# One transformer block on one core: fp32 products in two 64-column halves, and other places for steps of GpSimd and VectorE

**Trace summary.** How to read it: one execution, slowest core, us unless ns; L and a number is a source line. 1 busy time by engine, 2 the same in 40 slices (tenths; PEclk the granted TensorE clock), 3 DMA queues, 4 the chain that set the end, 5 groups by cost and what they waited for, 6 DMA issues and landing times.

```text
span 482.3 us, 14412 instructions
## 1 busy us (share of the span) xinstructions
PE 408.6 (85%) x6007; PEld 251.8 (52%) x6007; DVE 316.8 (66%) x719; ACT 254.1 (53%) x445; POOL 123.9 (26%) x159
## 2 busy tenths in 40 slices
PE   3448999777999899989999899999998999878662
PEld 2214665455546555665557555765465636635432
DVE  2758776856963998387855896489639744620835
ACT  1211366564666566655685458556665646665220
POOL 7624002502251233313240424032512200220210
PEclk9955599999999999998999999999999989999957
DMA  6165614141314241323214231414132300100000
GB/s 200 43 170 135 202 57 111 62 124 50 113 48 116 78 112 45 103 64 107 73 62 118 67 110 50 127 46 111 55 112 63 105 24 3 49 14 14 23 0 22
DMA packets 26043, 38.45 MB, mean 80 GB/s; under 512 B 5794, under 2 KB 20714, under 8 KB 23690
## 3 DMA queue, kind: packets, MB, share of 16 engines
q1 hardware_dynamic: 25978, 37.53, 26.9%
HBM read 26.35 MB, written 8.65 MB: 73 GB/s over the span
## 4 chain that ended last, share of the span: by engine, by line
PE 49%; DVE 21%; issue 11%; DMA 7%; ACT 4%; POOL 4%; SPq 3%; POOLq 0%; DVEq 0%; ACTq 0%
PE s_bank L447 10%; DVE negmax L778 8%; PE o_bank L498 8%; PE t_bank L480 6%; PE d_bank L554 5%; PE d_bank L547 4%; PE a_bank L518 3%; DVE count L845 3%; DVE xn L794 2%; POOL whole L1045 2%; PE a_bank L467 2%; PE s_bank L453 2%; DVE rot_s L814 2%; PE t_bank L485 2%; DMA den<-o_raw 1%
## 5 line engine op out<-in xcount | busy, mean ns | idle before, releaser
L778 DVE TENSOR_REDUCE negmax<-s_bank 128x1 f32<-128x448 f32 (+7 forms) x368 | 193.1, 564 | 94.9 <-PE s_bank L453 93.5
L664 ACT ACTIVATE probs<-t_bank 128x512 f32<-128x512 f32 x288 | 166.2, 596 | 109.9 <-PE t_bank L485 105.8
L447 PE MATMUL s_bank<-kf,qf 72*64 72x448 bf16 (+7 forms) x1024 | 125.4, 311 | 15.8 <-DVE negmax L778 12.3
L480 PE MATMUL t_bank<-qf,kf 74*64 74x512 bf16 (+7 forms) x1024 | 112.8, 290 | 6.5 <-ACT probs L664 3.5
L447 PEld LDWEIGHTS s_bank<-kf,qf 72*64 72x64 bf16 x1024 | 49.2, 113 | 77.9 <-DVE negmax L778 51.2
L498 PE MATMUL o_bank<-probs,v 128*32 128x512 f32 (+7 forms) x1024 | 77.7, 423 | 0.0
L453 PE MATMUL s_bank<-causal,identb 128*64 128x64 bf16 x1024 | 74.7, 200 | 0.0
L485 PE MATMUL t_bank<-causal_t,identb 128*64 128x64 bf16 x1024 | 64.2, 194 | 0.0
L480 PEld LDWEIGHTS t_bank<-qf,kf 74*64 74x64 bf16 x1024 | 40.4, 111 | 27.7 <-ACT probs L664 9.1
L485 PEld LDWEIGHTS t_bank<-causal_t,identb 128*64 128x64 bf16 x1024 | 47.3, 110 | 9.8
L453 PEld LDWEIGHTS s_bank<-causal,identb 128*64 128x64 bf16 x1024 | 48.8, 115 | 0.2
(11 more groups left out here) (106 smaller groups left out, 382.8 us busy)
## 6 DMA issues: line engine op xcount, KB each, us to landing
qf<-q_scr SPq DMA_DIRECT2D x15, 576.0 KB
kf<-k_scr SPq DMA_DIRECT2D x45, 192.0 KB
q_scr<-parts SPq DMA_DIRECT2D x24, 128.0 KB, 1.7
k_scr<-parts SPq DMA_DIRECT2D x24, 128.0 KB, 1.7
xa<-in_x SPq DMA_DIRECT2D x8, 256.0 KB, 4.5
o_t<-o_raw SPq DMA_DIRECT2D x60, 32.0 KB, 2.0
rden<-r_scr SPq DMA_DIRECT2D x15, 128.0 KB
out_y<-count SPq DMA_DIRECT2D x7, 256.0 KB, 2.4
```

The lines of the kernel that those rows point to most:

```text
L447: nc.tensor.matmul(bank[C * a:C * (a + 1), col:col + keys], qf[0:FR, slot, 2 * p + a, C * i:C * (i + 1)], kf[0:FR, slot, 2 * p + a, 0:keys ...
L480: nc.tensor.matmul(bank[C * a:C * (a + 1), col:col + w], kf[0:KX, slot, 2 * p + a, C * kb:C * (kb + 1)], qf[0:KX, slot, 2 * p + a, C * kb: ...
L664: nc.scalar.activation(probs[:, v, :], t_bank[u % 2][:, :], ACT.Exp, scale=SCALE).then_inc(e_done, 1)
L778: last = nc.vector.tensor_reduce(own[:, i, p:p + len(same)], cols, AX.X, ALU.max, negate=True)
```

**Old kernel.**

| | before |
|---|---|
| time, median of 3 runs | 486.86 us (484.73 to 497.31) |
| the profiled execution's own time | 484.03 us |
| its span | 482.3 us |
| TensorE matmuls (PE) busy | 408.6 us, 85% |
| VectorE (DVE) busy | 316.8 us, 66% |
| ScalarE (ACT) busy | 254.1 us, 53% |
| GpSimd (POOL) busy | 123.9 us, 26% |
| mean granted TensorE clock | 0.934 of 2.4 GHz |

**Task.**

```python
h = _layernorm(x, axis=-1) * (1 + ca) + sa
x = x + ga * _L0_attn_ref(h, qkv_w, qkv_b, proj_w, proj_b)   # causal, rotary q and k
h = _layernorm(x, axis=-1) * (1 + cb) + sb
x = x + gb * _L0_ffn_ref(h, W_fc, W_proj)
# _L0_ffn_ref
h = jnp.square(jax.nn.relu(jnp.einsum('bsd,fd->bsf', x, W_fc)))
y = jnp.einsum('bsf,df->bsd', h, W_proj)
# five steps of mem = 0.9 * mem + y - reset; the result is the share of steps with mem > 1
```

**Patch.** All fp32 products with weights of 128 columns for q and k, for the output projection and for both feed-forward layers, those of the last batch included, are issued as two products with 64 weight columns each, for the lower and the upper 64 partitions of the bank. The fp32 transposes, the products for the last sums and those of the modulation are left. On VectorE the five spike steps of a batch go from slots 41 to 45 to slots 41, 42, 44, 45 and 47, the product behind them from 46 to 48, the statistics and the normalising of the first layer norm from slots 15 and 19 to 13 and 17, and the second statistics from 19 to 20 except in the last batch. On GpSimd `residual_out` goes behind `deviation1`, and the split of an even half's maxima goes ahead of the remainders of q (`left(b + 2, 0, ...)`) and the rotary sum of k. The store of a batch's result goes behind the spread of q and k for the next half.

```diff
--- before.py
+++ after.py
@@ -406,13 +406,13 @@
                 if b > 0:
                     move_outputs(b - 1, 1)
                     spread_reciprocals(b - 1, 1)
-                if b > 1:
-                    store_out(b - 2)
                 if b + 3 < NB:
                     load_x(b + 3)
                 place_maxima(2 * b + 1)
                 if b + 1 < NB:
                     spread(2 * b + 3)
+                if b > 1:
+                    store_out(b - 2)
                 move_outputs(b, 0)
                 spread_reciprocals(b, 0)
                 if b + 2 < NB:
@@ -432,6 +432,13 @@
 
         @block.tensor
         def _(pe):
+            def by_halves(bank, cols, weights, data, start=True, stop=True):
+
+                for a in range(2):
+                    own = slice(C * a, C * (a + 1))
+                    last = nc.tensor.matmul(bank[own, cols], weights[:, own], data, start=start, stop=stop)
+                return last
+
             def scores_for_max(k):
                 n, unit = divmod(k, NS)
                 if k == 0:
@@ -515,8 +522,8 @@
                         pe.wait_ge(d_free, 1)
                     else:
                         pe.wait_ge(a_free, 3 * b + task)
-                    last = nc.tensor.matmul((d_bank if alone else a_bank)[:, :], wqk_sb[:, P * i:P * (i + 1)],
-                                            hT[:, :], start=True, stop=True)
+                    last = by_halves(d_bank if alone else a_bank, slice(0, SEQ), wqk_sb[:, P * i:P * (i + 1)],
+                                     hT[:, :])
                 else:
                     pe.wait_ge(a_free, 3 * b + (2 if b == 0 else 3))
                     reach(pe, m_free, 2 * b - 1)
@@ -534,8 +541,8 @@
                     pe.wait_ge(on_done, b + 1)
                     pe.wait_ge(wo_gated, b + 1)
                     for t in range(NT):
-                        last = nc.tensor.matmul(d_bank[:, P * t:P * (t + 1)], o_n[:, P * t:P * (t + 1)],
-                                                wo_g[:, b % 2, :], start=True, stop=True)
+                        cols = slice(P * t, P * (t + 1))
+                        last = by_halves(d_bank, cols, o_n[:, cols], wo_g[:, b % 2, :])
                 elif task == T2:
                     pe.wait_ge(x1_done, b + 1)
                     pe.wait_ge(xn2_done, b + 1)
@@ -544,15 +551,14 @@
                 elif task < Y_:
                     i = task - FC
                     pe.wait_ge(d_free, freed(b, task - 1))
-                    last = nc.tensor.matmul(d_bank[:, :], wfc_sb[:, P * i:P * (i + 1)], h2T[:, :],
-                                            start=True, stop=True)
+                    last = by_halves(d_bank, slice(0, SEQ), wfc_sb[:, P * i:P * (i + 1)], h2T[:, :])
                 else:
                     pe.wait_ge(d_free, freed(b, Y_ - 1))
                     pe.wait_ge(sq_done, NF * (b + 1))
                     for t in tokens:
+                        cols = slice(P * t, P * (t + 1))
                         for i in range(NF):
-                            last = nc.tensor.matmul(d_bank[:, P * t:P * (t + 1)], sq[:, i, P * t:P * (t + 1)],
-                                                    wpr_sb[:, i, :], start=(i == 0), stop=(i == NF - 1))
+                            last = by_halves(d_bank, cols, sq[:, i, cols], wpr_sb[:, i, :], i == 0, i == NF - 1)
                 if tokens[-1] == NT - 1:
                     last.then_inc(d_ready, 1)
 
@@ -640,18 +646,17 @@
             pe.wait_ge(d_free, freed(final - 1, Y_))
             for t, cols in enumerate(tokens):
                 pe.wait_ge(last_on, t + 1)
-                last = nc.tensor.matmul(d_bank[:, cols], o_n[:, cols], wo_g[:, final % 2, :], start=True, stop=True)
+                last = by_halves(d_bank, cols, o_n[:, cols], wo_g[:, final % 2, :])
             last.then_inc(d_ready, 1)
             d_task(final, T2)
             pe.wait_ge(d_free, freed(final, T2))
             for i in range(NF):
-                nc.tensor.matmul(last_hidden[i][:, :], wfc_sb[:, P * i:P * (i + 1)], h2T[:, :],
-                                 start=True, stop=True).then_inc(d_ready, 1)
+                by_halves(last_hidden[i], slice(0, SEQ), wfc_sb[:, P * i:P * (i + 1)], h2T[:, :]).then_inc(d_ready, 1)
             for i in range(NF):
                 pe.wait_ge(last_sq, i + 1)
                 for t, cols in enumerate(tokens):
-                    last = nc.tensor.matmul(d_bank[:, cols], sq[:, i, cols], wpr_sb[:, i, :],
-                                            start=(i == 0 and t == 0), stop=(i == NF - 1 and t == NT - 1))
+                    last = by_halves(d_bank, cols, sq[:, i, cols], wpr_sb[:, i, :], i == 0 and t == 0,
+                                     i == NF - 1 and t == NT - 1)
             last.then_inc(d_ready, 1)
 
         @block.scalar
@@ -934,14 +939,14 @@
                 maxima(k)
 
             ROTARY_AT = {-11: (0, 0), -10: (0, 1), -9: (0, 2), -7: (1, 0), -6: (1, 1), -5: (1, 2)}
-            SPIKES_AT = {41: 0, 42: 1, 43: 2, 44: 3, 45: 4}
+            SPIKES_AT = {41: 0, 42: 1, 44: 2, 45: 3, 47: 4}
 
             for u in range(SLOTS):
                 b, at = divmod(u, PER_BATCH)
                 if b + 2 < NB:
-                    if at - PER_BATCH == -21:
+                    if at - PER_BATCH == -23:
                         statistics1(b + 2)
-                    if at - PER_BATCH == -17:
+                    if at - PER_BATCH == -19:
                         normalise1(b + 2)
                     if at - PER_BATCH in ROTARY_AT:
                         rotary(b + 2, *ROTARY_AT[at - PER_BATCH])
@@ -952,14 +957,14 @@
                         reciprocals(b - 1, 1)
                     if at == 18:
                         residual1(b - 1)
-                    if at == 19:
+                    if at == (19 if b == final else 20):
                         statistics2(b - 1)
                     if at == (20 if b == final else 23):
                         normalise2(b - 1)
                 if b > 1:
                     if at + PER_BATCH in SPIKES_AT:
                         spikes(b - 2, SPIKES_AT[at + PER_BATCH])
-                    if at + PER_BATCH == 46:
+                    if at + PER_BATCH == 48:
                         gated_spikes(b - 2)
                 for k in range(scores_ahead(u - 1), scores_ahead(u)):
                     maxima(k)
@@ -1119,25 +1124,25 @@
             pool.wait_ge(rows_loaded, 16)
 
             for b in range(NB):
-                if b > 1:
-                    residual_out(b - 2)
                 split_maxima(2 * b + 1)
                 if b > 0:
                     normalise_outputs(b - 1)
                 if b + 2 < NB:
                     deviation1(b + 2)
+                if b > 1:
+                    residual_out(b - 2)
                 residual_in(b)
                 gate_projection(b)
                 if b > 0:
                     deviation2(b - 1)
                 if b + 2 < NB:
                     rotary_sum(b + 2, 0)
+                if b + 1 < NB:
+                    split_maxima(2 * b + 2)
+                if b + 2 < NB:
                     left(b + 2, 0, 1)
                     left(b + 2, 0, 2)
                     rotary_sum(b + 2, 1)
-                if b + 1 < NB:
-                    split_maxima(2 * b + 2)
-                if b + 2 < NB:
                     left(b + 2, 1, 1)
                     left(b + 2, 1, 2)
             residual_out(final - 1)
```

**Forecast.** TensorE was taken to bound most of a batch (49% of the chain), with VectorE taking over in stretches (21%). From 486.9 us, 12 for the halves, 3 for the split and 1 for the spikes gave 471 us, range 461 to 481.

**Effect.** Faster: a run takes 2.8% less time than it did.

The kernel after takes 470.88 us in the median (470.54 to 472.26), the kernel before 485.8 us in the same comparison (482.63 to 497.31). The ratio is 0.9717 with a 95% interval of 0.9669 to 0.9764: faster by 2.4 to 3.3%, or by 11.5 to 16 us. The profiled execution's span is 468.8 us at a mean granted clock of 0.921, against 482.3 us at 0.934 before.

The account below looks back on a forecast made before the run.

Parts of the forecast that it names:

- drain between tile sizes: TensorE, around 128-column fp32 blocks: array held about 0.2 us less, some 0.1 us more ahead; 0.27 us a block.
- The lines that the prediction gave: TensorE before: next matmul 0.22 of 0.39 us after 64-column scores; next load 1.08 of 1.16 us into a 128-column block.
- 11 blocks in a batch: TensorE: four of each layer, two of q and k, one projection, at 0.27 us: 3 us, 21 us in seven batches.
- a little over half: Share of TensorE's 21 us of savings counted as reaching the end: 12 us.
- ScalarE and VectorE are nearly as full there: Slots of the first layer: both engines nearly as full, the reason for counting only 12 us.
- earlier split of the maxima on GpSimd: Split ahead of remainders and second sum: most of TensorE's 7.8 us wait goes, part returns; 3 us gained.
- spread spike steps on VectorE: Spreading the spikes gives about 1 us, since VectorE's work stays the same and bounds those slots.
- part of that wait to return as waits for VectorE: Part of TensorE's 7.8 us wait for GpSimd's split returns as waits for VectorE, leaving 3 us gained.
- The way to no gain: TensorE: halves overlap only in part, each block about 0.4 us longer, up to 30 us, 505 us; slower by over 2%: 0.06.

**Why the prediction was right, and which of its terms were not.**

A batch, one of the eight sequences, is worked off in two half batches. Below, the first half is the one with the output projection, the products of q and k and the first feed-forward layer, and the second half the one with the values, the second layer and the spike steps. A block is one fp32 product with 128 weight columns, or the products of one token block. Half batches are compared where the granted clock was 1.00, in one execution of each kernel.

**The main cause.** The kernel became faster mainly because the fp32 products of TensorE now have the tile size of the bf16 products around them, 64 columns, so that the pauses at the change of size are gone. From the start of the last matmul ahead of a block to the start of the first behind it passed 1.21 us before and 0.95 us after for a block of the first layer, and 1.22 and 0.93 us for one of the second. With the products in halves alone and everything else as before, the kernel took 480.14 us against 487.41 us (ratio 0.979, 0.971 to 0.987), and a batch at full clock took 48.7 us, against 50.8 us before and 48.5 us with the whole change. So at full clock the halves alone bring 2.1 of 2.3 us.

**What the time alone does not rank.** The new order alone, with whole products, took 479.59 us and has the same ratio of 0.979 (0.971 to 0.986). By the times each part alone takes off 10 us, with intervals from 6 to 14, and each adds 3 to 4 us to the other. That the halves are the larger part rests on the full-clock half batches, in which the order alone saves 1.0 us. With the lowered clocks counted in, the nine half batches in the middle of the trace took 229.5 us before (from 144.22 to 373.73 us), 228.4 us with the halves alone, 223.3 us with the order alone and 218.4 us with both (from 145.88 to 364.25 us). The trace of the halves alone was its longest run, so this says less of the halves than of the clock (last section).

**The change of size, not the load.** The prediction took 0.2 us behind a block and 0.1 us ahead of it for what it called a drain between tile sizes, and counted 0.27 us a block. Between neighbours of 64 columns 0.26 and 0.29 us were measured. With the long products in quarters of 32 columns, which load less and differ from such neighbours just as whole tiles do, a block took 1.15 us, so 0.20 of 0.26 us is the change of size. Where the matmul ahead has 32 columns too, the block in quarters starts after 0.89 us instead of 1.00. The lines that the prediction gave show only 0.17 - 0.08 = 0.09 us behind a block and none ahead of it, so its size was a good guess more than a reading.

**The count of the blocks was too high.** The prediction counted 11 blocks in a batch at 0.27 us, 3 us. About three of them, two of the first layer and one of the second, stand behind products of probabilities and values with tiles of 32 columns. There the change ahead stays, and the halves save 0.15 us (from 2.06 to 1.91 us in the first layer). That makes about 2.7 us a batch, or 19 us in seven, and not 21.

**How much of it reaches the end.** The prediction let a little over half through, 12 of 21 us. With the halves alone 7 us by the medians and 10 us by the ratio were measured; at full clock 2.1 of the 2.7 us in a batch came through, which would be 15 us in seven. So 12 us is neither refuted nor confirmed. With the long blocks whole again the first half grew by 0.8 us, of 2 x 0.26 + 2 x 0.15 + 2 x 0.26 = 1.3 us that TensorE spends more. With the short ones whole again the second half grew by 0.5 us (0.3 to 1.0 against the single halves) of about 1.1 us. The prediction's reason was that ScalarE and VectorE are nearly as full there; VectorE is (21.29 of 26.09 us in the first half before), ScalarE is not (17.29 us).

**The new order: the term that was mis-sized.** The prediction had 3 us for the earlier split of the maxima on GpSimd and 1 us for the spread spike steps on VectorE. By itself the new order took 479.59 us against 487.41 us, 8 us less by the medians and 10 by the ratio; at full clock a batch is 1.0 us shorter (7 us in seven). In the second half, where the spikes are, the prediction had 1/7 = 0.14 us a batch and 0.6 us came in the median (0.4 to 0.6 in the single halves), with TensorE's waits for VectorE's maxima down from 12.3 to 8.3 us. That the spikes' places did this was only argued: the steps of the first layer norm and GpSimd's `residual_out` moved too, and none was moved alone. The split's 3 us are neither shown nor refuted. The first half was 0.4 us shorter with the new order alone (2.8 us in seven), within its scatter. With only the split put back in the kernel after, the time was 475.89 us, about 2 us more by the ratios, with intervals that overlap. The prediction expected part of that wait to return as waits for VectorE. It returned as waits for the row of maxima instead: with the split early that wait is 7.4 us, and with it put back 2.9 us, while 9.0 us of waiting for the split are there again.

**Why the sum held, partly by luck.** 12 + 3 + 1 = 16 us were forecast, and 13.8 us came (11.5 to 16). The forecast of 471 us met 470.88 us so closely because it started from 486.9 us, and the kernel before then had a median of 485.8 us. The sum held although the new order alone is worth more than twice its 4 us, because apart the two parts take off 10 us each by the ratios and together 14. At full clock it is 2.1 and 1.0 us a batch apart and 2.3 us together. The intervals of the times leave room for a plain sum (by the medians 7 and 8 us apart, 15 together), so that the parts overlap is likely and not shown. A reason would be that each takes TensorE time or waits out of the same slots, and that the second then meets the row of maxima (2.8 us of waits before, 7.4 us after). The prediction also had nothing on the clock (last section).

**The way to no gain did not occur.** It was that the two instructions of one half would hold up the other half, with 0.4 us more in each block. A block of the second layer takes 0.90 us to the next matmul, against 1.09 us whole; there is no such hold-up. Its price was also added up wrongly: 486.9 + 30 - 4 is 513 us, not 505.

**What to carry to other kernels.**

Look at how far the starts of the neighbours of a TensorE block lie apart, not at its busy time: of the 0.29 us saved in a short block only 0.10 us shows as busy time. Where a few blocks with one weight width stand among many with another, try bringing all to one width, even at the price of twice the instructions, and count each side of a block by the neighbour that it really has. Measure each part of a double change alone, and with intervals: here the two parts have the same ratio, and only the half batches tell them apart.

**What the runs showed of the hardware beyond that.**

An fp32 product in two instruction pairs of 64 columns takes no longer than one of 128, and four of 32 neither: the matmul records of a block of the first layer span 1.12 us whole, 1.06 us in halves and 1.06 us in quarters.

The granted clock fell in some second halves in the middle of the traces: in 9 of 25 in the five traces with the second layer in halves, and in 1 of 15 in the three without. Four of the nine are in the trace with the halves alone. In the kernel after TensorE was busy for 4.62 of 5 us and then 2.19 of 3 us, and the clock went from 1.00 to 0.55 (view by windows: length, busy us and instructions of PE, PEld, DVE, ACT, POOL, granted clock, DMA share, GB/s):

```profile
353.00:358.00 5.00, 4.62 (x88) 2.63 (x84) 4.21 (x9) 2.26 (x4) 0.46 (x2) 1.00 0.18 39
358.00:361.00 3.00, 2.19 (x32) 1.31 (x36) 3.00 (x7) 1.58 (x4) 0.00 (x0) 0.92 0.12 44
361.00:364.25 3.25, 3.25 (x38) 1.94 (x32) 1.38 (x3) 0.85 (x3) 2.34 (x2) 0.55 0.00 0
```

The same stretch of the batch before it ran at full clock, with TensorE hardly busier (2.35 of 3 us):

```profile
310.17:313.17 3.00, 2.35 (x44) 1.39 (x40) 3.00 (x7) 1.54 (x3) 0.22 (x1) 1.00 0.17 49
```

0.55 is close to the lower of its two levels, 1.2 GHz. That half took 25.39 us, 1.9 us more than the 23.50 us of the one before it. Four of five in the trace with the halves alone would be about 4 x 1.5 = 6 us, which is as much as the 5 to 8 us that lie between the 15 us that its shorter batches promise and the 7 to 10 us that were measured. But that trace is its longest run, and over the runs the mean clock does not sort the times: the shortest of the halves alone, 473.98 us, had 0.921, the longest 0.951. These are eight traces of one execution each, so that the halves bring the falls about is a suspicion, not shown.
